# Retention scores in two row tiles of 64 features, by sequence

## The chip, the cores and the metric

The kernel runs on one core of one Trainium2 chip. Its time is the device time of one launch, in microseconds, from the first to the last instruction of the core. All data is float32 apart from one bfloat16 table that the retention layers do not touch.

## The reference

Four blocks follow each other on 8 sequences of 256 tokens with 128 features: a selective scan, a soft decision tree, four retention layers with a feed-forward part each, and a mixture of eight experts. The change is in the retention layers. What one of them computes, cut to its core:

```python
Q = rotate((x @ Wq).reshape(B, S, 8, 16), cos, sin)
K = rotate((x @ Wk).reshape(B, S, 8, 16), cos, -sin)
V = (x @ Wv).reshape(B, S, 8, 16)
att = einsum('bnhd,bmhd->bhnm', Q, K) * Dm      # decay gamma_h ** (n - m), zero for n < m
Y = einsum('bhnm,bmhd->bnhd', att, V)
Y = norm_of_each_head(Y) * gn_s + gn_b
X1 = (swish(x @ Wg) * Y) @ Wo + X
X2 = gelu(layer_norm(X1) @ W1) @ W2 + X1
```

## The kernel before

The 2048 tokens are four groups `g` of 512, two sequences each. A group goes through a layer in some thirty steps (`stats1`, `norm1`, `turn1`, `rotate`, `spread`, `keys`, `scores`, `values`, `gate`, `states`, `mix`, `heads`, ... `ffn_down`). The table `SCHEDULE` gives every step a due time in units of one group's turn. `layer_order()` shifts it by `g`, sorts it, and so merges the steps of the four groups (which are then about one step of the table apart) into one list, `LAYER`. Every engine walks the same list and issues what it has to do for each step, strictly in that order, so the list sets the order of instructions on each engine. The first parts of layer 0 stand in `OPENING`, merged with the tree; the middle is a hardware loop of three turns over `LAYER`, with four groups in each; the last parts of layer 3 stand in `ENDING`, merged with the experts. A step that needs another engine waits on a semaphore. PSUM has eight banks of 128 x 512; `claim` makes TensorE wait until the last reader of a bank is done with it.

The retention is done in chunks of 64 tokens, eight chunks in a group (four in each sequence). Within a chunk the scores of all eight heads come from one matmul: `Ka` holds each chunk's keys twice, once with the even and once with the odd heads' features kept (mask `parity`, 2 x 64 columns, the stationary operand), and `Qp` holds its queries four times, each copy with the 32 features of one pair of heads kept (mask `pair`, 4 x 64 columns, the moving operand). The product is 128 x 256: a row is a parity and a key, a column a pair and a query. Both masked copies are made by ScalarE in step `spread` (L750), out of `Kr` and `Qr`, which GpSimd adds up (L575) from the rotated products of VectorE (L994).

Step `scores` has four parts, two chunks in each. TensorE writes part 0 and 2 into bank 2, part 1 and 3 into bank 3 (L1349); VectorE multiplies a finished bank by the causal mask into `Att` (L1008) and so frees it. Then `states` (L1357, masked on VectorE in L1017, which frees the banks 4 and 5), and `mix` (L1369 for what earlier chunks left behind, L1375 for the chunk itself; the latter writes into four strips of 32 output rows, which are column tiles of the array). `values` (L1330) writes into two strips of 64 output rows.

Lines that the prediction's steps go through, in the order in which they follow each other for TensorE and VectorE within one turn of a group:

- `ffn_down`: TensorE L1146 (16 instructions), VectorE adds to the residual in L1049.
- `stats1`: VectorE L830 and L834, then GpSimd L472 and L474 (the reciprocal root); `norm1`: VectorE L845; `turn1`: TensorE L1139, a transpose.
- `keys`: TensorE L1340. `out_turn`: TensorE L1139. `out`: TensorE L1146 (8 instructions), VectorE L1041.
- `stats2`, `norm2`, `ffn_turn`: the same lines as stats1, norm1 and turn1, for another group.
- `gate`: TensorE L1146, VectorE L999.
- `rotate`: TensorE L1322, four projections of 128 x 512 into the banks 1, 4, 5 and 1, VectorE L994.
- `ffn_up`: TensorE L1401; `heads`: TensorE L1383, VectorE L1023.

A float32 matmul appears in the trace as two matmul instructions, each with its own weight load. So a 128 x 256 score matmul is two instructions, and a part of two chunks is four.

## Time and profile before

| | |
|---|---|
| runs, us | 904.27, 901.36, and one of 2293.99 |
| median, us | 904.27 |
| profiled execution: span, us | 902.2 |
| mean granted TensorE clock over the span | 0.911 |
| TensorE busy | 77% |
| VectorE busy | 79% |
| ScalarE busy | 44% |
| GpSimd busy | 60% |

The profiled execution's span, 902.2 us from the first to the last instruction, lies between the two runs that agree, so nothing that matters lies around it. The shares are means over the whole span: the scan fills roughly its first 390 us, the tree comes next, the retention layers run from about 440 to 790 us, and the experts end it. A row of a view names an engine, a line of the kernel, the tiles written and read, the shape, and how many instructions were merged into it. In square brackets stands how long the engine had been idle just before, and which line of which engine ended that. PEld is TensorE's weight load, which runs beside its matmuls. A matmul's own duration reaches past the moment at which the next may start, so the distance between two starts tells what it costs a busy TensorE.

### The profile page before, as it was taken

Reading aid. Unit: us, or ns where it says so; the run is one execution under the profiler, and the core shown is the slowest. Engines: PE = TensorE matmul, PEld = TensorE weight load, DVE = VectorE, ACT = ScalarE, POOL = GpSimd, SP = SyncE. Lnnn points to the kernel's source line nnn. Section 1 sums busy time; section 2 is a strip of 40 time slices with the busy share of each in tenths; the row PEclk is TensorE's granted clock in tenths of the full one; section 3 lists DMA queues with packets and bytes.
Section 4 is the critical chain, followed back from the end, with each engine's and each line's share of the span. In section 5 each row is a group of like instructions: output and inputs, shape, how many; then the busy total and the mean of one; then the engine's idle time right before and its main releaser. Section 6 shows DMA issues by size and latency. Waiting matters only on the chain. (4 is left out here: it accounts for less than half of the span.)

```text
span 902.2 us, 13308 instructions
## 1 busy us (share of the span) xinstructions
PE 694.0 (77%) x4382; PEld 446.9 (50%) x4384; DVE 710.4 (79%) x1531; ACT 400.5 (44%) x594; POOL 540.6 (60%) x427
## 2 busy tenths in 40 slices
PE   3995666566576665547478999989998999978985
PEld 1442222222222222426266777757776777756764
DVE  4589999997999999674657777757775777677986
ACT  1984333432424332054465555445444444444641
POOL 5125777765767676475647667746775777753322
PEclk9998888998879989857799999989999999998998
DMA  8000000000000000000000000000000000000000
GB/s 289 0 1 0 0 0 0 0 0 0 0 0 0 0 0 1 0 0 1 1 2 1 2 19 11 13 3 19 10 12 3 19 10 12 3 0 1 13 12 24
DMA packets 7015, 10.88 MB, mean 12 GB/s; under 512 B 560, under 2 KB 5296, under 8 KB 6576
## 3 DMA queue, kind: packets, MB, share of 16 engines
q1 hardware_dynamic: 6960, 10.12, 3.4%
q8 instruction: 38, 0.62, 0.3%
q14 instruction: 17, 0.14, 0.0%
HBM read 9.07 MB, written 1.05 MB: 11 GB/s over the span
## 5 line engine op out<-in xcount | busy, mean ns | idle before, releaser
L533 POOL TENSOR_TENSOR arena<-arena 128x1024 f32<-128x1024 f32 x64 | 206.6, 3248 | 87.7 <-DVE arena L916 51.0
L1211 PE MATMUL psum<-arena,Cs 128*128 128x512 f32 x256 | 149.6, 717 | 104.5 <-POOL arena L533 104.5
L916 DVE TENSOR_TENSOR_SCAN arena<-arena 128x1024 f32<-128x1024 f32 x64 | 207.1, 3275 | 0.0
L682 ACT ACTIVATE arena<-arena 128x1020 f32<-128x1020 f32 x64 | 73.2, 1145 | 173.9 <-DVE arena L916 171.1
L1211 PEld LDWEIGHTS psum<-arena,Cs 128*128 128x128 f32 x256 | 53.9, 222 | 177.8 <-POOL arena L533 133.2
L472 POOL TENSOR_TENSOR ve<-mv,eps 128x4 f32<-128x4 f32 x52 | 11.2, 215 | 167.3 <-DVE mv L834 167.3
L580 POOL TENSOR_TENSOR arena<-arena,mhalf 128x32 f32<-128x32 f32 x16 | 86.8, 5426 | 2.0 <-DVE arena L1033 2.0
L750 ACT ACTIVATE arena<-arena,Cs 128x512 f32<-128x512 f32 x96 | 62.2, 713 | 48.2 <-POOL arena L575 48.2
L1146 PE MATMUL psum<-Wl,arena 128*128 128x128 f32 x512 | 72.7, 294 | 5.5 <-ACT arena L777 4.0
L1139 PE MATMUL psum<-Cs,arena 128*128 128x128 f32 x240 | 39.7, 292 | 47.0 <-ACT arena L693 23.3
L911 DVE TENSOR_TENSOR arena<-arena,psum 128x1024 f32<-128x1024 f32 x64 | 74.3, 1200 | 0.6 <-PE psum L1205 0.6
L1146 PEld LDWEIGHTS psum<-Wl,arena 128*128 128x128 f32 x512 | 66.0, 205 | 12.3 <-issue 6.7
L1349 PE MATMUL psum<-arena 128*128 128x256 f32 x256 | 68.8, 392 | 3.5 <-ACT arena L750 3.5
L1023 DVE TENSOR_REDUCE arena<-psum 128x32 f32<-128x512 f32 x16 | 11.0, 690 | 66.5 <-PE psum L1383 66.5
L1322 PE MATMUL psum<-arena,Wl 128*128 128x512 f32 x128 | 59.9, 613 | 0.9 <-issue 0.9
L1139 PEld LDWEIGHTS psum<-Cs,arena 128*128 128x128 f32 x240 | 30.3, 149 | 58.6 <-ACT arena L693 24.6
L474 POOL TENSOR_TENSOR rs<-ve,mhalf 128x4 f32<-128x4 f32 x52 | 52.7, 1013 | 4.1
L994 DVE TENSOR_TENSOR arena<-psum,Cs 128x512 f32<-128x512 f32 x64 | 43.7, 690 | 10.7 <-PE psum L1322 9.6
L575 POOL TENSOR_TENSOR arena<-arena 128x512 f32<-128x512 f32 x32 | 46.0, 1438 | 9.5 <-DVE arena L994 9.5
L1146 PEld LDWEIGHTS psum<-Wd,arena 128*128 128x128 f32 (+1 forms) x320 | 40.5, 195 | 16.2 <-issue 9.2
L1008 DVE TENSOR_TENSOR arena<-psum,Cs 128x512 f32<-128x512 f32 x64 | 43.8, 685 | 5.7 <-PE psum L1349 5.3
L1349 PEld LDWEIGHTS psum<-arena 128*128 128x128 f32 x256 | 44.1, 193 | 8.4 <-ACT arena L750 4.0
(162 smaller groups left out, 1360.3 us busy)
## 6 DMA issues: line engine op xcount, KB each, us to landing
Wl<-wl SPq DMA_DIRECT2D x4, 384.0 KB, 3.1
Wa<-wa SPq DMA_DIRECT2D x1, 1251.0 KB, 6.9
Wd<-wd SPq DMA_DIRECT2D x1, 1100.0 KB, 12.1
X<-x SPq DMA_DIRECT2D x4, 256.0 KB, 7.6
Sel<-sel SPq DMA_DIRECT2D x1, 1024.0 KB, 9.4
Wl<-wl SPq DMA_DIRECT2D x4, 256.0 KB, 3.3
out<-X SPq DMA_DIRECT2D x4, 256.0 KB, 2.3
Wl<-wl SPq DMA_DIRECT2D x4, 192.0 KB, 2.4
```

The costliest lines, as they stand in the source:

```text
L474: pool.tensor_tensor(rs[:, g * GT:(g + 1) * GT], ve[:, g * GT:(g + 1) * GT], mhalf[:, 0:GT], ALU.pow).then_inc(rstd_ready, 1)
L533: pool.tensor_tensor(Hc[:, h], Hs[:, r, h], Crows[:, r], ALU.mult).then_inc(hc_ready, 1)
L580: pool.tensor_tensor(gst[:, cols], gst[:, cols], mhalf[:], ALU.pow).then_inc(rstd_ready, 1)
L682: act.activation(Da[:, h].rearrange(seq, s=S)[:, :, 1:], Dt[:, h, cols].rearrange(seq, s=S)[:, :, 1:], ACT.Exp, scale=Aneg[:, bass.ds(pair ...
L750: ins = act.activation(copies[:, chunks, i * CHUNK:(i + 1) * CHUNK], rows[:, half].rearrange("p (c n) -> p c n", n=CHUNK), ACT.Identity, s ...
L911: dve.tensor_tensor(Dbu[:, h], Dtu[:, h, cols], psum[:, 4 * GC:6 * GC], ALU.mult).then_inc(b_used, 1)
L916: dve.tensor_tensor_scan(Hs[:, r, h], Da[:, h], Dbu[:, h], 0.0, ALU.mult, ALU.add).then_inc(scanned, 1)
L1139: ins = pe.transpose(dst[:, tile(k)], src3[:, g * GT + k, :], ident)
L1146: ins = pe.matmul(dst[:, k * width:(k + 1) * width], r[:, tile(k)], w, start=i == 0, stop=i == len(rows) - 1)
L1211: ins = pe.matmul(bank[2 * h + c][:], ident, Hc[:, h, group(c)], start=False, stop=False, skip_group_check=True)
L1322: pe.matmul(claim(what, k, layer, g), Wl[:, WL["qk"]][:, tile(k)], Ht[:, group(g)], start=True, stop=True).then_inc(proj.sem, 1)
L1349: ins = pe.matmul(bank[2 + part % 2][:, c * 256:(c + 1) * 256], Ka[:, i, :], Qp[:, i, :], start=True, stop=True)
```

## The change

The mask `pair` gets two columns instead of four: a feature belongs to copy 0 or 1 by the parity of its pair number. So `Qp` has two copies of 64 columns, and each copy keeps 32 features in rows 0 to 63 and 32 in rows 64 to 127. The contraction over 128 features is split into two over 64, rows 0 to 63 (t = 0, heads 0 to 3) and rows 64 to 127 (t = 1, heads 4 to 7), each a matmul of 64 rows x 128 stationary columns x 128 moving columns. Tile t writes into bank 2 + t. Step `scores` has two parts instead of four, one for each sequence (four chunks), and a part fills both banks. VectorE masks both banks in one step, with two instructions of 512 columns, each of which writes into 128 of the 256 columns of four chunks of `Att`. The two removed lines of `SCHEDULE` are parts 1 and 3; part 1 now stands where part 2 stood.

```diff
-CS, CS_W = offsets(("ident", P), ("causal", CHUNK), ("same_head", P), ("parity", PARITY), ("pair", PAIR),
+CS, CS_W = offsets(("ident", P), ("causal", CHUNK), ("same_head", P), ("parity", PARITY), ("pair", 2),
...
-    c[:, CS["pair"]] = k[:, None] // (2 * DH) == np.arange(PAIR)
+    c[:, CS["pair"]] = k[:, None] // (2 * DH) % 2 == np.arange(2)
...
-    (1.158, "spread", 1), (1.301, "keys", 0), (1.474, "scores", 0), (1.522, "values", 0), (1.601, "scores", 1),
-    (1.655, "gate", 0), (1.693, "scores", 2), (1.771, "states", 0), (1.831, "scores", 3), (1.937, "mix", 0),
+    (1.158, "spread", 1), (1.301, "keys", 0), (1.474, "scores", 0), (1.522, "values", 0),
+    (1.655, "gate", 0), (1.693, "scores", 1), (1.771, "states", 0), (1.937, "mix", 0),
...
-                        count = (PARITY, PAIR)[part]
+                        count = (PARITY, 2)[part]
...
-                        dve.wait_ge(*scores.at(layer, g, part + 1))
-                        if part == 0:
-                            dve.wait_ge(*added.at(layer, g - 1))
-                        by_query = "p (c q) -> p c q"
-                        mask = Cs[:, CS["causal"]].unsqueeze(1).broadcast_to((P, 2 * PAIR, CHUNK))
-                        att = Att[:, 2 * part:2 * part + 2, :].rearrange("p c n -> p (c n)").rearrange(by_query, q=CHUNK)
-                        dve.tensor_tensor(att, bank[2 + part % 2].rearrange(by_query, q=CHUNK), mask, ALU.mult).then_inc(masked.sem, 1)
+                        by_query = "p (c j q) -> p c j q"
+                        mask = Cs[:, CS["causal"]].unsqueeze(1).unsqueeze(1).broadcast_to((P, SEQ_CHUNKS, 2, CHUNK))
+                        for t in range(2):
+                            dve.wait_ge(*scores.at(layer, g, 2 * part + t + 1))
+                            if part == t == 0:
+                                dve.wait_ge(*added.at(layer, g - 1))
+                            att = Att[:, SEQ_CHUNKS * part:SEQ_CHUNKS * (part + 1), 2 * CHUNK * t:2 * CHUNK * (t + 1)]
+                            dve.tensor_tensor(att.rearrange("p c (j q) -> p c j q", q=CHUNK),
+                                              bank[2 + t].rearrange(by_query, j=2, q=CHUNK), mask, ALU.mult).then_inc(masked.sem, 1)
...
-                        pe.wait_ge(*masked.at(layer, g, part - 1))
-                        for c in range(2):
-                            i = chunk0 + 2 * part + c
-                            ins = pe.matmul(bank[2 + part % 2][:, c * 256:(c + 1) * 256], Ka[:, i, :], Qp[:, i, :], start=True, stop=True)
-                        ins.then_inc(scores.sem, 1)
+                        pe.wait_ge(*masked.at(layer, g, 2 * part))
+                        for c in range(SEQ_CHUNKS):
+                            i = chunk0 + SEQ_CHUNKS * part + c
+                            for t in range(2):
+                                rows = slice(64 * t, 64 * (t + 1))
+                                ins = pe.matmul(bank[2 + t][:, tile(c)], Ka[rows, i, :], Qp[rows, i, :], start=True, stop=True)
+                                if c == SEQ_CHUNKS - 1:
+                                    ins.then_inc(scores.sem, 1)
```

The change moves instructions at three places of a group's turn in the loop. A row is a line of the kernel, the operation, the tiles written and read, the output's shape, and how many stand in a row (one matmul here is two instructions of the trace); REGISTER_ALU rows compute the thresholds of waits. The lines of the changed kernel are up to five higher: L1353 is the score matmul, L1009 its mask, L1043 the `out` addition, L1019 the mask of `states`.

On TensorE, from `out_turn` to `states`, before:

```order
L1139 MATMUL psum<-Cs,arena 128x128 x4
L1349 MATMUL psum<-arena 128x256 x2
L1146 MATMUL psum<-Wl,arena 128x128 x4
L1301 REGISTER_ALU
L1330 MATMUL psum<-Wl,arena 64x64 x16
L1349 MATMUL psum<-arena 128x256 x2
L1139 MATMUL psum<-Cs,arena 128x128 x4
L1301 REGISTER_ALU
L1146 MATMUL psum<-Wl,arena 128x128 x4
L1349 MATMUL psum<-arena 128x256 x2
L1357 MATMUL psum<-arena 128x128 x6
L1349 MATMUL psum<-arena 128x256 x2
```

The same stretch of TensorE, changed:

```order
L1141 MATMUL psum<-Cs,arena 128x128 x4
L1353 MATMUL psum<-arena 128x128 x8
L1148 MATMUL psum<-Wl,arena 128x128 x4
L1303 REGISTER_ALU
L1332 MATMUL psum<-Wl,arena 64x64 x16
L1141 MATMUL psum<-Cs,arena 128x128 x4
L1303 REGISTER_ALU
L1148 MATMUL psum<-Wl,arena 128x128 x4
L1353 MATMUL psum<-arena 128x128 x8
L1362 MATMUL psum<-arena 128x128 x6
```

Four score steps of two matmuls became two of eight, one before `out` and one between `gate` and `states`.

On VectorE, from the addition after `ffn_down` to `norm1`, before:

```order
L1049 TENSOR_TENSOR arena<-psum,arena 128x512
L830 BN_STATS st<-arena 128x6 x4
L130 REGISTER_ALU
L832 MEMSET scratch 128x1
L834 BN_AGGR mv<-st 128x2 x4
L1004 REGISTER_ALU
L1008 TENSOR_TENSOR arena<-psum,Cs 128x512
L1041 TENSOR_TENSOR arena<-psum,arena 128x512
L842 REGISTER_ALU
L845 TENSOR_SCALAR arena<-arena,mv,rs 128x128 x4
```

The same stretch of VectorE, changed:

```order
L1051 TENSOR_TENSOR arena<-psum,arena 128x512
L830 BN_STATS st<-arena 128x6 x4
L130 REGISTER_ALU
L832 MEMSET scratch 128x1
L834 BN_AGGR mv<-st 128x2 x4
L1007 REGISTER_ALU
L1009 TENSOR_TENSOR arena<-psum,Cs 128x4x128 x2
L1043 TENSOR_TENSOR arena<-psum,arena 128x512
L842 REGISTER_ALU
L845 TENSOR_SCALAR arena<-arena,mv,rs 128x128 x4
```

Two masks instead of one now stand ahead of the `out` addition and of `norm1`.

On VectorE, later in the same turn, from the end of `var` to the masks of `states`, before:

```order
L1033 TENSOR_SCALAR arena<-arena 128x32
L1008 TENSOR_TENSOR arena<-psum,Cs 128x512
L842 REGISTER_ALU
L845 TENSOR_SCALAR arena<-arena,mv,rs 128x128 x4
L999 SCALAR_TENSOR_TENSOR arena<-arena,psum 128x512
L1008 TENSOR_TENSOR arena<-psum,Cs 128x512
L1012 REGISTER_ALU
L1017 TENSOR_TENSOR arena<-psum,Cs 128x384
L1012 REGISTER_ALU
L1017 TENSOR_TENSOR arena<-psum,Cs 128x384
L1008 TENSOR_TENSOR arena<-psum,Cs 128x512
```

And changed:

```order
L1035 TENSOR_SCALAR arena<-arena 128x32
L842 REGISTER_ALU
L845 TENSOR_SCALAR arena<-arena,mv,rs 128x128 x4
L999 SCALAR_TENSOR_TENSOR arena<-arena,psum 128x512
L1009 TENSOR_TENSOR arena<-psum,Cs 128x4x128 x2
L1014 REGISTER_ALU
L1019 TENSOR_TENSOR arena<-psum,Cs 128x384
L1014 REGISTER_ALU
L1019 TENSOR_TENSOR arena<-psum,Cs 128x384
```

The mask ahead of `norm2` is gone, and the one behind the masks of `states` has moved ahead of them.

## Rows read from the trace of the kernel before

**Rows 1.** The page: busy time of each engine, share of the span, instructions

```profile
PE 694.0 (77%) x4382; PEld 446.9 (50%) x4384; DVE 710.4 (79%) x1531; ACT 400.5 (44%) x594; POOL 540.6 (60%) x427
```

**Rows 2.** Busy time by stretch: length, PE, PEld, DVE, ACT, POOL, then granted clock

```profile
470.00:500.00 30.00, 25.10 (x262) 20.29 (x251) 21.60 (x70) 17.15 (x31) 17.44 (x17) 0.94 0.01 2
512.00:590.00 78.00, 76.76 (x724) 61.15 (x725) 61.14 (x178) 40.01 (x68) 52.33 (x37) 1.00 0.04 13
```

**Rows 3.** Timeline, TensorE, one group's turn in the loop: start us, us

```profile
514.80 0.60 PE L1139 MATMUL psum<-Cs,arena 128*128 128x128 f32 x4
...
515.24 1.03 PE L1349 MATMUL psum<-arena 128*128 128x256 f32 x4
...
516.10 1.14 PE L1146 MATMUL psum<-Wl,arena 128*128 128x128 f32 x8
...
517.18 1.15 PE L1330 MATMUL psum<-Wl,arena 128*64 128x64 f32 x32
...
518.26 1.13 PE L1349 MATMUL psum<-arena 128*128 128x256 f32 x4
...
519.23 0.60 PE L1139 MATMUL psum<-Cs,arena 128*128 128x128 f32 x4
...
521.42 1.50 PE L1357 MATMUL psum<-arena 128*128 128x128 f32 x12
...
522.76 1.03 PE L1349 MATMUL psum<-arena 128*128 128x256 f32 x4
...
524.06 3.63 PE L1322 MATMUL psum<-arena,Wl 128*128 128x512 f32 x8
...
527.53 0.88 PE L1369 MATMUL psum<-arena 128*128 128x192 f32 x6
...
528.34 0.66 PE L1375 MATMUL psum<-arena 128*32 128x64 f32 x32
...
528.92 0.98 PE L1369 MATMUL psum<-arena 128*128 128x192 f32 x6
```

**Rows 4.** Timeline, VectorE, the same turn

```profile
514.35 0.69 DVE L1049 TENSOR_TENSOR arena<-psum,arena 128x512 f32<-128x512 f32 x1 [0.91 <-PE psum L1146]
...
516.39 0.69 DVE L1008 TENSOR_TENSOR arena<-psum,Cs 128x512 f32<-128x512 f32 x1
...
517.28 0.69 DVE L1041 TENSOR_TENSOR arena<-psum,arena 128x512 f32<-128x512 f32 x1 [0.20 <-PE psum L1146]
517.89 1.10 DVE L845 TENSOR_SCALAR arena<-arena,mv,rs 128x128 f32<-128x128 f32 x4
...
519.91 0.28 DVE L834 BATCH_NORM_AGGREGATE mv<-st 128x2 f32<-128x6 f32 x3
...
521.60 1.11 DVE L845 TENSOR_SCALAR arena<-arena,mv,rs 128x128 f32<-128x128 f32 x4
...
523.82 1.01 DVE L1017 TENSOR_TENSOR arena<-psum,Cs 128x384 f32<-128x384 f32 x2
...
532.88 0.69 DVE L1023 TENSOR_REDUCE arena<-psum 128x32 f32<-128x512 f32 x1 [3.86 <-PE psum L1383]
...
535.25 0.69 DVE L1049 TENSOR_TENSOR arena<-psum,arena 128x512 f32<-128x512 f32 x1 [0.41 <-PE psum L1146]
```

**Rows 5.** Timeline, GpSimd's root for `norm2`, and TensorE's load for bank 4

```profile
520.55 1.01 POOL L474 TENSOR_TENSOR rs<-ve,mhalf 128x4 f32<-128x4 f32 x1
...
524.53 0.19 PEld L1322 LDWEIGHTS psum<-arena,Wl 128*128 128x128 f32 x1 [0.24 <-DVE arena L1017]
```

**Rows 6.** Timeline, first scores of two groups in the opening

```profile
454.81 1.63 PE L1349 MATMUL psum<-arena 128*128 128x256 f32 x4 [2.37 <-ACT arena L750]
...
473.39 1.13 PE L1349 MATMUL psum<-arena 128*128 128x256 f32 x4 [1.14 <-ACT arena L750]
```

**Rows 7.** Timeline, `mix` of the last group in the ending

```profile
785.95 0.95 PE L1369 MATMUL psum<-arena 128*128 128x192 f32 x6 [0.86 <-DVE arena L1017]
```

**Rows 8.** The page's group of ScalarE's masked copies: busy us, mean ns

```profile
L750 ACT ACTIVATE arena<-arena,Cs 128x512 f32<-128x512 f32 x96 | 62.2, 713 | 48.2 <-POOL arena L575 48.2
```

More of the change, by code:

```diff
@@ L72 @@
 WL, WL_W = offsets(("qk", 4 * P), ("v", P), ("g", P), ("wo", P), ("gn", 2 * P), ("w1", 2 * P), ("w2", 2 * P))
-CS, CS_W = offsets(("ident", P), ("causal", CHUNK), ("same_head", P), ("parity", PARITY), ("pair", PAIR),
+CS, CS_W = offsets(("ident", P), ("causal", CHUNK), ("same_head", P), ("parity", PARITY), ("pair", 2),
                    ("tq", 2 * S), ("tk", 2 * S), ("rank", EXPERTS))
 PER_LAYER_VECTOR = 2 * G * (3 * GT - 1) + 3 * G
-PER_LAYER_SCALAR = G * (1 + (PARITY - 1) + (PAIR - 1))
+PER_LAYER_SCALAR = G * (1 + (PARITY - 1) + 1)
 PER_LAYER_POOL = 2 * G + 2 * G
@@ L317, in four_blocks @@
         gst = take(G * 96)
-        Qp = take(2 * CHUNKS * PAIR * CHUNK).rearrange("p (c n) -> p c n", n=PAIR * CHUNK)
+        Qp = take(2 * CHUNKS * 2 * CHUNK).rearrange("p (c n) -> p c n", n=2 * CHUNK)
         Ka = take(2 * CHUNKS * P).rearrange("p (c n) -> p c n", n=P)
```

## The prediction

> **What bounds the kernel now.** I read the page first: over the whole span VectorE and TensorE are both busy for over three quarters [rows 1], which names no bound, since scan, tree, layers and experts are averaged. So I asked for busy time by stretch. In the loop, from 512 to 590 us, TensorE is busy for 76.76 of 78 us at full clock (1.00, the 2.4 GHz level), VectorE for 61.14, GpSimd for 52.33, ScalarE for 40.01 [rows 2]. The timeline then shows the turn of one group, which repeats every 20.90 us, from one addition behind `ffn_down` to the next (514.35 to 535.25) [rows 4]; the three loop turns hold 12 of them. TensorE's steps follow each other almost without a hole, so TensorE is the bound. But how far behind is the next engine? In VectorE's rows I look at what TensorE needs from it. `norm1` starts at 517.89 and runs 1.10, so it ends at 518.99; `turn1`, which transposes its result, starts at 519.23 [rows 3, 4]. That is a slack of 0.2. And the masks of `states` free bank 4 at about 524.35 (half of the two instructions that start at 523.82); TensorE loads the weights for it at 524.53, and the matmul itself could start at 524.93, behind the first projection (524.06 and two of eight instructions in 3.47 us, 0.434 each) [rows 3 to 5]. Counted to the load, that is 0.4 of slack. From 514.35 on VectorE waits a mere 0.20 before it has delivered both. So two chains run side by side around the same cycle: TensorE's own work, and VectorE from `ffn_down` to the masks of `states`, behind which come the rest of `rotate`, `mix`, `ffn_up`, `heads` and `ffn_down` on TensorE again. VectorE's 3.86 us of idle before `heads` [rows 4] is no reserve: it lies behind that delivery, where VectorE waits for TensorE.
>
> **What TensorE saves.** Before, a part of two chunks costs 0.86 (515.24 to 516.10), four of them 3.45 in a turn [rows 3]. A 128-column instruction with fresh weights costs 0.112 (12 in 1.34, 521.42 to 522.76) [rows 3]. After the change a part is 16 such instructions. If the two row tiles run at the same time, they take 8 slots, 0.89; if not, 16 slots, 1.79. No row shows row tiles. The nearest are the column tiles: 32 instructions of 64 columns, half a slot of 0.056 each, would take 1.79 one by one, but take 0.58 in four strips (528.34 to 528.92) and 1.08 in two (517.18 to 518.26) [rows 3], that is 8 and 16 half slots with 0.13 and 0.18 to get out. Getting in costs 0.19: the 8 instructions of `out` ahead of the two-strip stretch take 1.08 instead of 0.89 (516.10 to 517.18) [rows 3]. So the strips run in parallel, and I take the same for row tiles, weight loads included, with 0.35 for in and out. Two parts then cost 2 x (0.89 + 0.35) = 2.48 instead of 3.45, and TensorE has 0.97 less to do in a turn.
>
> The Trainium skill (TensorE: Matmul & The Clock Gate, LDWEIGHTS) says that a weight load costs its columns and that fewer rows don't shorten it. So the change doubles the weight-load work, and if the loads of the two tiles went one behind the other, the 16 slots would be the cost: by that rule alone the sum would be the one of the serial rival below. The strips' 0.58 [rows 3] speaks for parallel loads, in column tiles.
>
> **What the other engines save.** ScalarE makes two copies of 0.713 fewer in every group [rows 8], 1.43. In the loop nothing waits for it. In the opening TensorE waits for these copies with the first scores of two groups, 2.37 and 1.14 [rows 6]. The first wait gets 1.43 shorter. The second goes, but VectorE then has its second mask in front (0.61, below), which leaves about 0.5. I take 2.0 gained, between 0 and 2.6.
>
> **What VectorE's order costs.** Its masks are four instructions of 512 columns as before; I leave their time at 0.69, and count 0.61 for one in a row with others, the distance from the `out` addition to `norm1` (517.28 to 517.89) [rows 4]. The output in four pieces and the mask with one dimension more are not in the trace; other broadcast forms take the same, so I bound this at 0 to 0.1 for each.
>
> What changes is where they stand. Step by step for the turn in the rows:
> - The first part must be complete for the mask of tile 0. It starts at 515.24, gets in (0.19), its seventh slot has passed after 0.78, and its last instruction takes 0.27 to land (0.11 and the 0.16 by which a 128-column row reaches past the next start: 521.42 + 1.50 against 522.76 [rows 3]), and VectorE starts 0.04 later, as with `out` (517.24, 517.28) [rows 3, 4]. That is 516.52, against 516.39 now, when VectorE did not wait at all: +0.13.
> - Two masks instead of one stand ahead of the `out` addition: 516.52 + 1.22 = 517.74 instead of 517.28. The 0.20 that VectorE waited there for `out` is used up; `out` itself is finished at about 517.6. So +0.46, and the same for `norm1`, which ends at 519.45. TensorE, done with `values` by about 518.7, waits some 0.8 for `turn1`. Behind that wait are queued `gate`, the second scores and `states`.
> - `stats2` is 0.46 later. From its last aggregate (519.91 + 0.28) to `norm2` (521.60) pass 1.41, which GpSimd's root takes (it ends at 521.56) [rows 4, 5]. The mask that stood there is gone, but the root is no faster: VectorE now idles where it masked. `norm2` stays 0.46 late; nothing is won back.
> - Between `gate` and the masks of `states` stand two masks instead of one: +0.61. The masks of `states` start 1.07 late, and bank 4 is free at 525.42 instead of 524.35.
> - TensorE loads the weights at 525.60 (0.18 behind, as now) and has nothing left to hide the 0.19 of the load: the second projection can start between 525.60 and 525.79, against 524.93 now. I take 0.77 later, between 0.67 and 0.86. The banks 5 and 1 are free in time, half a microsecond and 1.2 us behind bank 4, while a projection takes 0.87.
>
> All that follows, up to the next `ffn_down`, is TensorE's own work in the same order, so the turn takes 20.90 + 0.77 = 21.67. The saved 0.97 and these 0.77 stand as waits of TensorE ahead of `turn1` and inside `rotate`. In 12 turns: +9.2. In the ending `mix` of the last group already waits 0.86 for the masks of `states` [rows 7], with no slack, so there up to 1.07 more; I take 0.7, since a later step waits on other chains too.
>
> Idle TensorE could lose its clock: in the opening it was busy 25.10 of 30 us at a mean clock of 0.94, in the loop 76.76 of 78 at 1.00 [rows 2]. With 1.7 us idle in 21.7 it stays well above the opening; I count nothing, and up to 3 us above.
>
> **Sum.** 9.2 - 2.0 + 0.7 = 7.9 on the profiled span of 902.2, 910.1. The median of the runs shown is 904.27, 2.1 above that span, so I forecast **912**. With a turn between 0.5 and 1.1 longer (masks 0 to 0.1 slower, in and out 0.1 off) and the bounds of opening and ending, this case alone runs from 907 to 918. About 2% of the time, 18 us, is what a measurement of this kernel can tell from no change.
>
> **Rivals.**
> - TensorE stays the bound, because VectorE's masks are ready earlier than I count or `norm1` is not as tight: then the 0.97 are gained in all 16 groups, 15.5 us, 889; with in and out at no cost 3.45 - 1.79 = 1.66 each, 26.6 us, 878. For it speaks TensorE's 98% in the loop [rows 2]; against it the 0.2 and 0.4 of slack that two masks moved ahead must use up. The Trainium skill (TensorEngine Tiling (Array Packing), Theoretical Speedup) promises up to 2x for a contraction of 64, which would be that case; no row shows row tiles. 0.13.
> - The row tiles do not overlap, so the change does not do what it says: 16 slots a part. Tile 0 is complete six slots, 0.67, later, VectorE waits 0.8 at the first mask, and the turn grows by 0.77 + 0.68 = 1.45. 12 turns 17.4, the opening then +0.5 (TensorE has 0.83 more per group, against the 2.0), the ending 1.4: 923.6, over 2% slower from the point at which a turn grows by 1.4. For it: doubled weight loads through one array; against it: the strips. 0.17.
> - In between: the chain binds, but TensorE's earlier steps give it back, so a turn changes by less than 0.4 either way: 896 to 907. 0.12.
>
> **How the numbers follow.** The forecast has 0.58. The range of 897 to 925 takes in it, the case in between and nearly all of the serial case (0.84 together). Faster by over 2% (below 886) needs the first rival with cheap switching, 0.04. Slower by over 2% (above 922) is most of the serial case and a little of the forecast's upper tail, 0.13. Within 2% 0.83.
>
> **What would show it.** In the changed profile: score instructions in pairs some 0.11 apart (right) or each 0.11 behind the last (serial rival); TensorE idle ahead of the `turn1` transpose with `norm1` as its releaser, and inside `rotate` with the masks of `states`; VectorE idle ahead of `norm2` behind GpSimd's root; a turn of about 21.7. If a turn is 20 or less, my chain through VectorE was no bound; if the masks of 512 columns take much over 0.69, the new output form is what I got wrong; if the granted clock in the loop drops below 0.97, the idle time cost more than itself.

## The result and the profile after

The changed kernel takes 908.91 us (median; 907.78 to 911.76), the kernel before 902.82 beside it. The ratio is 1.0078, with a 95% interval of 1.0053 to 1.0103: slower by about 0.8%, and the interval leaves out 1. The profiled execution has a span of 905.9, the one before 902.2.

I read the profile after in the order in which I read the one before. First the page's engine line, then busy time by stretch (length, PE, PEld, DVE, ACT, POOL, granted clock), to be held against [rows 1, 2]:

```profile
PE 679.2 (75%) x4640; PEld 429.4 (47%) x4640; DVE 709.2 (78%) x1531; ACT 381.1 (42%) x562; POOL 541.0 (60%) x427
```

```profile
470.00:500.00 30.00, 23.86 (x274) 19.10 (x272) 22.70 (x76) 13.14 (x23) 20.57 (x17) 0.94 0.00 1
512.00:590.00 78.00, 71.53 (x765) 54.75 (x765) 58.99 (x175) 33.10 (x56) 52.38 (x36) 1.00 0.05 13
```

TensorE has more instructions and less busy time: in the loop 71.53 of 78 us instead of 76.76, at the same full clock. And yet the kernel is slower. So where does TensorE stand idle? The timeline of TensorE, for the first turn of the loop, which answers to [rows 3, 5]:

```profile
511.47 0.60 PE L1141 MATMUL psum<-Cs,arena 128*128 128x128 f32 x4
512.00 1.16 PE L1353 MATMUL psum<-arena 64*128 64x128 f32 x16
513.09 1.16 PE L1148 MATMUL psum<-Wl,arena 128*128 128x128 f32 x8
...
516.24 0.66 PE L1141 MATMUL psum<-Cs,arena 128*128 128x128 f32 x4 [0.92 <-DVE arena L845]
...
522.21 0.30 PEld L1324 LDWEIGHTS psum<-arena,Wl 128*128 128x128 f32 x2 [0.69 <-DVE arena L1019]
...
524.89 0.88 PE L1374 MATMUL psum<-arena 128*128 128x192 f32 x6
```

And VectorE in the same turn, against [rows 4]:

```profile
511.01 0.69 DVE L1051 TENSOR_TENSOR arena<-psum,arena 128x512 f32<-128x512 f32 x1 [0.92 <-PE psum L1148]
...
513.28 1.29 DVE L1009 TENSOR_TENSOR arena<-psum,Cs 128x512 f32<-128x512 f32 x2 [0.25 <-PE psum L1353]
...
514.48 0.68 DVE L1043 TENSOR_TENSOR arena<-psum,arena 128x512 f32<-128x512 f32 x1
515.08 1.11 DVE L845 TENSOR_SCALAR arena<-arena,mv,rs 128x128 f32<-128x128 f32 x4
...
518.79 1.11 DVE L845 TENSOR_SCALAR arena<-arena,mv,rs 128x128 f32<-128x128 f32 x4 [0.61 <-POOL rs L474]
...
520.41 1.28 DVE L1009 TENSOR_TENSOR arena<-psum,Cs 128x512 f32<-128x512 f32 x2
521.61 1.01 DVE L1019 TENSOR_TENSOR arena<-psum,Cs 128x384 f32<-128x384 f32 x2
...
532.62 0.69 DVE L1051 TENSOR_TENSOR arena<-psum,arena 128x512 f32<-128x512 f32 x1 [0.41 <-PE psum L1148]
```

The turn, from one `ffn_down` addition to the next, is 21.61 (511.01 to 532.62) where it was 20.90. The steps can be set side by side, each counted from the addition that opens the turn:

| step | before | predicted | after |
|---|---|---|---|
| first mask starts | 2.04 | 2.17 | 2.27 |
| `out` addition | 2.93 | 3.39 | 3.47 |
| `norm1` on VectorE | 3.54 | 4.00 | 4.07 |
| `turn1` on TensorE | 4.88 | about 5.2 | 5.23 |
| `norm2` | 7.25 | 7.71 | 7.78 |
| masks of `states` | 9.47 | 10.54 | 10.60 |
| load behind bank 4 | 10.18 | 11.25 | 11.20 |
| `mix` on TensorE | 13.18 | 13.95 | 13.88 |
| next addition | 20.90 | 21.67 | 21.61 |

Three waits show the cause: TensorE's 0.92 ahead of `turn1`, released by `norm1`; the 0.69 of the weight load inside `rotate`, released by the masks of `states`; and VectorE's 0.61 behind the root. Before, the load's wait was 0.24 [rows 5], and the other two were too small to be listed. This first turn has a further 0.40 of TensorE ahead of `rotate`, with no releaser in the profile. The third turn does not have it and is as long (21.61); there the wait inside `rotate` stands on the matmuls themselves:

```profile
565.43 2.84 PE L1324 MATMUL psum<-arena,Wl 128*128 128x512 f32 x6 [0.48 <-DVE arena L1019]
```

Then the groups of the masks and of the copies by line (busy, mean ns, idle before), against [rows 8]:

```profile
L1009 DVE TENSOR_TENSOR arena<-psum,Cs 128x512 f32<-128x512 f32 x64 | 41.1, 684 | 6.7 <-PE psum L1353 6.7
L750 ACT ACTIVATE arena<-arena,Cs 128x512 f32<-128x512 f32 x64 | 42.6, 714 | 55.5 <-POOL arena L575 55.5
```

To divide the difference of the spans, 3.7, I took the first addition and the thirteenth (twelve turns). The thirteenth, before and after, in VectorE's timeline:

```profile
775.65 0.69 DVE L1049 TENSOR_TENSOR arena<-psum,arena 128x512 f32<-128x512 f32 x1 [0.34 <-PE psum L1146]
```

```profile
781.47 0.69 DVE L1051 TENSOR_TENSOR arena<-psum,arena 128x512 f32<-128x512 f32 x1 [0.34 <-PE psum L1148]
```

Up to the first addition -3.3 (511.01 against 514.35), in twelve turns +9.2 (270.46 against 261.30), behind them -2.1. The profiled execution was the fastest of the four. Each profile is of one execution, so differences of a microsecond outside the loop are less certain than the turn, which repeats.

### The profile page after: what moved, and what is told of

It is laid out like the page before. It is cut to its first block and busy times, and to the rows that moved or that the text cites. A ratio compares the mean times of both kernels' runs of the same rounds, so it can differ in the third digit from the quotient of the medians.

```text
span 905.9 us, 13784 instructions
## 1 busy us (share of the span) xinstructions
PE 679.2 (75%) x4640; PEld 429.4 (47%) x4640; DVE 709.2 (78%) x1531; ACT 381.1 (42%) x562; POOL 541.0 (60%) x427
## 5 line engine op out<-in xcount | busy, mean ns | idle before, releaser
L1148 PE MATMUL psum<-Wl,arena 128*128 128x128 f32 x512 | 69.9, 286 | 5.5 <-ACT arena L777 4.0
L1324 PE MATMUL psum<-arena,Wl 128*128 128x512 f32 x128 | 63.2, 624 | 6.7 <-DVE arena L1019 4.8
L1148 PEld LDWEIGHTS psum<-Wl,arena 128*128 128x128 f32 x512 | 62.7, 196 | 10.9 <-issue 6.7
L750 ACT ACTIVATE arena<-arena,Cs 128x512 f32<-128x512 f32 x64 | 42.6, 714 | 55.5 <-POOL arena L575 55.5
L994 DVE TENSOR_TENSOR arena<-psum,Cs 128x512 f32<-128x512 f32 x64 | 44.1, 690 | 12.2 <-PE psum L1324 11.2
L845 DVE TENSOR_SCALAR arena<-arena,mv,rs 128x128 f32<-128x128 f32 x160 | 44.3, 342 | 11.5 <-POOL rs L474 11.5
L830 DVE BATCH_NORM_STATS2 st<-arena 128x6 f32<-128x128 f32 x208 | 45.1, 279 | 3.2 <-ACT arena L693 2.3
L1009 DVE TENSOR_TENSOR arena<-psum,Cs 128x512 f32<-128x512 f32 x64 | 41.1, 684 | 6.7 <-PE psum L1353 6.7
```

What stands on the lines that cost most here:

```text
L830: own.put(dve.bn_stats(st3[:, t, :], src3[:, t, :]))
L1148: ins = pe.matmul(dst[:, k * width:(k + 1) * width], r[:, tile(k)], w, start=i == 0, stop=i == len(rows) - 1)
L1324: pe.matmul(claim(what, k, layer, g), Wl[:, WL["qk"]][:, tile(k)], Ht[:, group(g)], start=True, stop=True).then_inc(proj.sem, 1)
```

## The experiments

The theory was the prediction's: VectorE's chain, lengthened by masks that stand further ahead, sets the turn, and what TensorE saves is idle time. The rivals were that the row tiles themselves cost time, that ScalarE's copies matter, or that another chain is just as late.

| kernel | turn, us | twelve turns | median, us | before beside it | ratio, 95% interval |
|---|---|---|---|---|---|
| before | 20.87 | 261.3 | 902.82 | | |
| the change | 21.61 | 270.5 | 908.91 | 902.82 | 1.0078 (1.0053 to 1.0103) |
| e1_masks_behind_states | 20.95 | 263.2 | 902.14 | 902.88 | 0.9982 (0.9967 to 0.9998) |
| e2_tiles_in_turn | 21.96 | 274.9 | 916.58 | 902.88 | 1.0138 (1.0113 to 1.0163) |
| e3_four_copies | 21.60 | 270.5 | 911.88 | 902.88 | 1.0085 (1.0057 to 1.0113) |
| e4_before_paired | 21.86 | 272.2 | 918.56 | 902.88 | 1.0165 (1.0141 to 1.0189) |
| e5_masks_spread | 20.94 | 261.8 | 904.08 | 903.50 | 1.0010 (0.9999 to 1.0020) |
| e6_part0_only | 21.49 | 266.1 | 907.75 | 903.50 | 1.0073 (1.0049 to 1.0097) |
| e7_reordered_tiles | 20.79 | 260.8 | 900.95 | 902.84 | 0.9975 (0.9957 to 0.9992) |
| e8_reordered_before | 21.96 | 275.0 | 920.28 | 902.84 | 1.0183 (1.0155 to 1.0212) |
| e9_turn1_ahead | 20.39 | 255.5 | 898.19 | 904.36 | 0.9927 (0.9915 to 0.9939) |
| e10_before_turn1_ahead | 21.17 | 265.4 | 908.95 | 904.02 | 1.0057 (1.0042 to 1.0073) |

The turn is the usual distance between two `ffn_down` additions inside the loop.

**e1_masks_behind_states.** The changed kernel, with the masks of the second part moved on VectorE behind the masks of `states`; TensorE's order is as in the change.

```diff
-    (1.655, "gate", 0), (1.693, "scores", 1), (1.771, "states", 0), (1.937, "mix", 0),
+    (1.655, "gate", 0), (1.693, "scores", 1), (1.771, "states", 0), (1.800, "mask", 1), (1.937, "mix", 0),
...
-                    if what == "scores":
+                    if (what, part) in (("scores", 0), ("mask", 1)):
```

> Row tiles as in the changed kernel, but VectorE masks the second part behind the masks of states instead of ahead of them; TensorE's order is unchanged. Theory A (VectorE's order sets the turn): the masks of states start about 1.2 us earlier, the second projection no longer waits, and a turn falls from 21.6 to about 20.9 us (20.8 to 21.1, since rotate's fourth projection may now wait 0.1 for VectorE); 12 turns give 8 us, so about 901 us, a little under the kernel before. Theory B (the loss comes from TensorE itself: getting in and out of row tiles, or banks 2 and 3 that no longer alternate): the turn stays at 21.6, about 909 us.

The turn fell from 21.61 to 20.95. The timeline of one turn (addition at 533.65):

```profile
538.88 0.66 PE L1141 MATMUL psum<-Cs,arena 128*128 128x128 f32 x4 [0.91 <-DVE arena L845]
...
542.89 0.60 PE L1141 MATMUL psum<-Cs,arena 128*128 128x128 f32 x4
543.05 1.01 DVE L1019 TENSOR_TENSOR arena<-psum,Cs 128x384 f32<-128x384 f32 x2
543.33 3.71 PE L1324 MATMUL psum<-arena,Wl 128*128 128x512 f32 x8
```

The masks of `states` start 9.40 behind the addition and `rotate` runs through in 3.71. So two masks of 0.6 in that place made 0.66 of the change's 0.7. (The kernel before has one mask there, so e1 goes a step further than back.) The wait ahead of `turn1` is still there, 0.91, and from it on TensorE has no listed wait up to `rotate`: that is the next bound.

**e2_tiles_in_turn.** All four chunks of tile 0 first, then those of tile 1.

```diff
-                        for c in range(SEQ_CHUNKS):
-                            i = chunk0 + SEQ_CHUNKS * part + c
-                            for t in range(2):
+                        for t in range(2):
+                            for c in range(SEQ_CHUNKS):
+                                i = chunk0 + SEQ_CHUNKS * part + c
```

> The changed kernel with the four chunks of tile 0 first and then the four of tile 1, so that consecutive matmuls are of one tile and little can overlap. Theory A: tile 0 is complete at the same time as now, tile 1 about 0.9 us later, the out addition waits for out (0.6 to 0.7 us late), all else follows; a turn grows from 21.6 to about 22.25, in all about 917 us. If TensorE's work were the bound, both parts would show: 1.8 us a turn, about 930 us. If TensorE overlaps the tiles in this order too: 909 us, and instructions still in pairs.

The timeline shows the part and what follows it on TensorE, and the addition of `out`:

```profile
537.39 1.71 PE L1353 MATMUL psum<-arena 64*128 64x128 f32 x16
...
539.03 1.16 PE L1148 MATMUL psum<-Wl,arena 128*128 128x128 f32 x8
...
540.22 0.69 DVE L1043 TENSOR_TENSOR arena<-psum,arena 128x512 f32<-128x512 f32 x1 [0.27 <-PE psum L1148]
```

A part now takes 1.64 (537.39 to 539.03) instead of 1.09 (512.00 to 513.09), with the same sixteen instructions. By their single starts in the trace, the sixteen of the change go in eight pairs, 0.007 us apart within a pair and 0.112 from pair to pair (0.21 from the first pair to the second); here only three pairs run together, and the other ten start some 0.11 apart. So the row tiles do run in parallel, if the program alternates between them. The first mask starts 2.27 behind the addition, as in the change, because tile 0 is done just as soon; the turn of 21.96 comes by `out`, for which VectorE now waits 0.27, so that its addition starts 3.82 behind the other instead of 3.47. A turn of 22.25 was expected: the mechanism came, but half as large, since the tiles still overlap in part.

**e3_four_copies.** ScalarE makes four copies again, two of which nobody reads.

```diff
...
-                        count = (PARITY, 2)[part]
+                        count = (PARITY, 4)[part]
...
```

> The changed kernel, but ScalarE makes four masked copies of the queries again; the two extra ones are read by nobody. Theory A: the loop's turn stays at 21.6 (ScalarE has time there), and the opening gives back what the two copies won, 2.0 us (0.5 to 3.3): about 911 us, with the first score instructions of the first group about 1.4 us later. Rival: the opening's gain is TensorE's shorter scores, and nothing changes (909 us).

The turn is the same, 21.60. The first scores in the opening, in TensorE's timeline of the change and then of this kernel:

```profile
443.88 5.56 PE L1324 MATMUL psum<-arena,Wl 128*128 128x512 f32 x8 [0.92 <-issue]
...
453.02 1.16 PE L1353 MATMUL psum<-arena 64*128 64x128 f32 x16 [0.94 <-ACT arena L750]
```

```profile
445.48 6.06 PE L1324 MATMUL psum<-arena,Wl 128*128 128x512 f32 x8 [0.92 <-issue]
...
456.33 1.39 PE L1353 MATMUL psum<-arena 64*128 64x128 f32 x16 [2.65 <-ACT arena L750]
...
475.45 1.16 PE L1353 MATMUL psum<-arena 64*128 64x128 f32 x16 [1.14 <-ACT arena L750]
```

Both waits of [rows 6] are back, 2.65 and 1.14. From the first projection to the first scores it takes 10.85 instead of 9.14. In the loop the copies cost nothing. What they cost in all, 0.0007 of the ratio, lies within the intervals, so the 2.0 expected is not shown in the time. In the profiles the first addition comes 6.0 later than in the change (517.05 against 511.01), but not all of that can be the copies: 1.6 of it stands ahead of the first projection, before any copy is made. 1.7 comes up to the first scores, and 2.7 behind them, where the mean granted clock was 0.92 (456.33 to 517.05) against 0.97 in the change (453.02 to 511.01).

**e4_before_paired.** The kernel before, full rows and four parts, with the parts put next to each other so that VectorE's masks stand where the change puts them.

```diff
-    (1.158, "spread", 1), (1.301, "keys", 0), (1.474, "scores", 0), (1.522, "values", 0), (1.601, "scores", 1),
-    (1.655, "gate", 0), (1.693, "scores", 2), (1.771, "states", 0), (1.831, "scores", 3), (1.937, "mix", 0),
+    (1.158, "spread", 1), (1.301, "keys", 0), (1.474, "scores", 0), (1.522, "values", 0), (1.475, "scores", 1),
+    (1.655, "gate", 0), (1.693, "scores", 2), (1.771, "states", 0), (1.694, "scores", 3), (1.937, "mix", 0),
```

> The kernel before (128-row scores, four copies), with only the order changed: parts 0 and 1 stand together ahead of out, parts 2 and 3 together between gate and states, so VectorE's masks stand where the changed kernel has them. Theory A: the out addition is 0.9 us later (two masks ahead, and out itself 0.86 later on TensorE), the masks of states 1.5 us later, and a turn grows from 20.87 to about 22.1; 12 turns give 15 us, about 918 us. Theory B (order does not matter, TensorE's sum of work does): no change, 903 us.

Without any row tile the turn grows to 21.86, with the waits of the change (addition at 539.96):

```profile
543.68 0.69 DVE L1041 TENSOR_TENSOR arena<-psum,arena 128x512 f32<-128x512 f32 x1 [0.20 <-PE psum L1146]
...
545.44 0.66 PE L1139 MATMUL psum<-Cs,arena 128*128 128x128 f32 x4 [0.72 <-DVE arena L845]
...
547.99 1.11 DVE L845 TENSOR_SCALAR arena<-arena,mv,rs 128x128 f32<-128x128 f32 x4 [0.62 <-POOL rs L474]
...
550.33 3.92 PE L1322 MATMUL psum<-arena,Wl 128*128 128x512 f32 x8
```

So the order, of the parts on TensorE and of their masks on VectorE, costs 1.0 in a turn (1.2 was expected), and the row tiles give back 0.25 of it: `out` comes sooner behind a shorter part, and its addition starts at 3.47 in the turn instead of 3.72.

**e5_masks_spread and e6_part0_only.** Here the second mask of the first part goes behind `stats2`, where VectorE waits for the root; e5 has it beside the edit of e1 (its diff), e6 alone (there the second part's masks stay in `scores` 1).

```diff
-    (1.158, "spread", 1), (1.301, "keys", 0), (1.474, "scores", 0), (1.522, "values", 0),
+    (1.158, "spread", 1), (1.301, "keys", 0), (1.474, "scores", 0), (1.522, "values", 0), (1.550, "mask", 0),
...
-                    if what == "scores":
+                    tiles = {("scores", 0): (0,), ("mask", 0): (1,), ("mask", 1): (0, 1)}.get((what, part), ())
+                    if tiles:
...
-                        for t in range(2):
+                        for t in tiles:
```

> Row tiles, and VectorE's masks moved out of both hot places: the second mask of part 0 stands between stats2 and var, where VectorE idled 0.6 us behind GpSimd's root, and part 1's masks stand behind those of states. Theory A: norm1, turn1 and norm2 start about 0.6 us earlier than with part 1's masks moved alone, but the second scores now wait for the moved mask, so states, ffn_turn and rotate come only 0.26 earlier: a turn of about 20.7 us (20.95 with part 1 moved alone), 3 us less in all, about 899 us, ratio to the kernel before 0.995. Theory B (a turn of 20.9 is TensorE's own limit, since its steps before it was 20.87 long): no change from 902.

> Only the second mask of part 0 is moved between stats2 and var; part 1's masks stay ahead of those of states, as in the changed kernel. Theory A: the masks of states come 0.6 us earlier than in the changed kernel, the second projection about 0.5, so a turn of 21.1 us (21.0 to 21.2) instead of 21.6, about 903 us. If only the place ahead of the masks of states mattered: 21.6 and 909 us.

Both fell short: 20.94 and 21.49 where 20.7 and 21.1 were expected. The timeline of e5 (addition at 534.26):

```profile
537.53 0.69 DVE L1044 TENSOR_TENSOR arena<-psum,arena 128x512 f32<-128x512 f32 x1 [0.32 <-PE psum L1149]
...
539.30 0.66 PE L1142 MATMUL psum<-Cs,arena 128*128 128x128 f32 x4 [0.72 <-DVE arena L845]
...
541.08 1.16 PE L1354 MATMUL psum<-arena 64*128 64x128 f32 x16 [0.22 <-DVE arena L1010]
```

Of the 0.6 that the mask took ahead of the `out` addition, 0.32 is now a wait for `out` itself, so `turn1` comes 0.19 sooner; and the second scores wait 0.22 for the moved mask, which frees their bank. The gain is spent two steps on. In e6 the masks of the second part still stand ahead of those of `states`:

```profile
543.69 1.02 PE L1325 MATMUL psum<-arena,Wl 128*128 128x512 f32 x2
544.40 1.01 DVE L1020 TENSOR_TENSOR arena<-psum,Cs 128x384 f32<-128x384 f32 x2
544.99 2.84 PE L1325 MATMUL psum<-arena,Wl 128*128 128x512 f32 x6 [0.28 <-DVE arena L1020]
```

So of the two places at which the change puts a mask further ahead, the one ahead of the masks of `states` decides (0.66 for moving it, 0.12 for moving the other).

**e7_reordered_tiles and e8_reordered_before.** To take the wait ahead of `turn1` away, other work of TensorE has to stand there: `norm1` goes behind `stats2`, the second scores, `gate` and `states` go ahead of `turn1`. e7 is the change with the edit of e1 and that order (its diff); e8 is the kernel before with it, its four parts at 1.474, 1.560, 1.610 and 1.630.

```diff
-    (0.292, "stats1", 0), (0.531, "norm1", 0), (0.641, "turn1", 0), (0.845, "rotate", 0), (0.931, "spread", 0),
+    (0.292, "stats1", 0), (0.550, "norm1", 0), (0.641, "turn1", 0), (0.845, "rotate", 0), (0.931, "spread", 0),
...
-    (1.655, "gate", 0), (1.693, "scores", 1), (1.771, "states", 0), (1.937, "mix", 0),
+    (1.600, "gate", 0), (1.530, "scores", 1), (1.620, "states", 0), (1.800, "mask", 1), (1.937, "mix", 0),
...
-    (3.180, "scale", 0), (3.323, "out_turn", 0), (3.494, "out", 0), (3.533, "stats2", 0), (3.645, "norm2", 0),
+    (3.180, "scale", 0), (3.323, "out_turn", 0), (3.494, "out", 0), (3.533, "stats2", 0), (3.590, "norm2", 0),
```

> Row tiles with the list rearranged where the traces showed waits: VectorE does stats2 ahead of norm1, so that norm1 fills the time of GpSimd's root; TensorE does the second scores, gate and states ahead of turn1, in the time in which it waited for norm1; part 1's masks stand behind those of states. Theory A (the turn is the longest chain through VectorE, the root and TensorE, and TensorE's 1.27 us saved can be used once VectorE's order allows it): rotate starts about 0.7 us earlier in the turn than with part 1's masks moved alone, a turn of about 20.3 us, about 895 us, ratio to before 0.99. Theory B (20.9 is a floor of something else): 902 to 904 us.

> The kernel before (128-row scores, four parts) with the same rearrangement of its list. Theory A: TensorE's own work (20.9 us of it in a turn) stays the bound, so 20.8 to 20.9 a turn and 902 to 904 us: the rearrangement alone gives nothing. If the rearrangement itself were the gain, this kernel would fall to the same 895 us.

Both expectations were too good by 0.5 and 1.1 in a turn. The timeline of e7 shows why:

```profile
540.67 0.60 PE L1141 MATMUL psum<-Cs,arena 128*128 128x128 f32 x4
...
541.31 0.78 ACT L728 ACTIVATE arena<-psum,Lnc 128x512 f32<-128x512 f32 x1 [1.18 <-PE psum L1141]
...
542.14 0.66 PE L1141 MATMUL psum<-Cs,arena 128*128 128x128 f32 x4 [0.87 <-ACT arena L728]
```

`turn1` and `ffn_turn` both write bank 0. Next to each other, the second waits 0.87 until ScalarE has copied the first one out. e8 has the same wait.

**e9_turn1_ahead.** e7 with `turn1` between `gate` and `states`.

```diff
-    (0.292, "stats1", 0), (0.550, "norm1", 0), (0.641, "turn1", 0), (0.845, "rotate", 0), (0.931, "spread", 0),
+    (0.292, "stats1", 0), (0.550, "norm1", 0), (0.610, "turn1", 0), (0.845, "rotate", 0), (0.931, "spread", 0),
```

> The order of e7_reordered_tiles with the transposes of norm1 (turn1) between gate and states instead of behind states, so that ScalarE's copy of bank 0 (0.78) lies beside the matmuls of states. Theory (a chain of waits sets the turn, and the 0.87 wait of ffn_turn on that copy was its last link): the wait goes, rotate starts about 0.5 earlier, and the turn falls from 20.79 to about 20.3; 12 turns give 6, so 895 and a ratio near 0.991. Rival (some other chain is just as late, so removing one wait uncovers the next): 899 to 902, ratio 0.996 to 0.999, with a turn of 20.7 to 20.8 and a new wait of some 0.4 to 0.9 elsewhere. Second rival: turn1 now waits for norm1 itself, with states queued behind it, and the turn gets longer, 21 or more, 904 and up.

The timeline of one turn (addition at 551.54) has no listed wait left between that addition and `ffn_down`'s 0.33 at its end:

```profile
558.07 0.66 PE L1141 MATMUL psum<-Cs,arena 128*128 128x128 f32 x4
558.56 1.50 PE L1362 MATMUL psum<-arena 128*128 128x128 f32 x12
...
558.76 0.78 ACT L728 ACTIVATE arena<-psum,Lnc 128x512 f32<-128x512 f32 x1
...
559.99 0.65 PE L1141 MATMUL psum<-Cs,arena 128*128 128x128 f32 x4
...
569.84 2.05 PE L1148 MATMUL psum<-Wl,arena 128*128 128x128 f32 x16 [0.33 <-ACT arena L777]
```

The turn is 20.39 where about 20.3 was expected, and the kernel is faster than before: 0.9927 (0.991 was expected), or 6.2 us. It is the fastest version of this study.

**e10_before_turn1_ahead.** Is that the order alone? The kernel before, in the order of e9 (the diff is against e8).

```diff
-    (0.292, "stats1", 0), (0.550, "norm1", 0), (0.641, "turn1", 0), (0.845, "rotate", 0), (0.931, "spread", 0),
+    (0.292, "stats1", 0), (0.550, "norm1", 0), (0.605, "turn1", 0), (0.845, "rotate", 0), (0.931, "spread", 0),
```

> The kernel before (four parts, full rows) in the order that e9_turn1_ahead gave the row tiles: e8_reordered_before with turn1 between gate and the third scores. Theory (the order of e9 needs the time that the tiles save on TensorE; here TensorE is busy in all but 0.3 to 0.5 of a turn and can't get below about 20.5): the 0.87 wait of ffn_turn goes, the turn falls from 21.96 to about 20.6 to 21.1, 900 to 907, ratio 0.997 to 1.005, so no gain over before. Rival (the order alone gives the gain of e9 and the tiles nothing): turn 20.4, 898, ratio 0.993.

It is slower than before, 1.0057, with a turn of 21.17, just above the 20.6 to 21.1 expected. Four parts cannot stand in quite the places of two: one mask still stands ahead of those of `states` here, and none in e9. But TensorE's only listed wait in a turn is the 0.33 ahead of `ffn_down`, so that mask is not what holds it. Neither half gives the gain: the order alone +0.3 in a turn, the change alone +0.7, both together -0.5. No run has row tiles in the old four parts, so the tiles by themselves, without merged parts, are not measured.

## Why the prediction was right

It said 912, with 897 to 925, and within 2% of before; 908.91 was measured. The mechanism and the turn in the loop came as worked out. That the total is so near is partly luck: on the profiled spans the sum was 7.9 and the measured difference 3.7, with all of the error in the opening and the ending; and the median that the forecast started from, 904.27, was 1.5 above the one measured beside the change. Nor is 2% the least that can be told from no change, as the prediction has it: the interval is a quarter of a percent to either side. Point by point:

- **The bound.** That two chains run side by side in the loop, with 0.2 and 0.4 of slack, holds. TensorE was busy 98% and had 1.1 less to do, and the turn still grew. The Trainium skill (TensorEngine Tiling (Array Packing), PSUM Bottleneck) says that tiling speeds up TensorE but not the reading of PSUM. The trace agrees: a mask takes 684 ns as it did (0.69 [rows 4]). What decided is its place.
- **What TensorE saves.** I took 0.35 for in and out. Measured are 1.09 for a part, and 0.09 more ahead of it (511.47 to 512.00 for four transposes, that took 0.44 [rows 3]). A part costs 1.18 instead of 1.24, and two save 1.09 instead of 0.97. (The sum counts four parts of 0.86 before; the second, behind the strips of `values`, took 0.97, 518.26 to 519.23 [rows 3]. With it 1.2 is saved.) This term was off by 0.1 to 0.2, and nothing hung on it.
- **VectorE's order.** The table of steps above follows the working to 0.1 everywhere. The first mask came 0.10 later than predicted, because the last score instruction of tile 0 (start 512.88, 0.27 long) lands 0.13 ahead of it and not 0.04; the turn of 21.61 is 0.06 shorter than predicted. e1 and e4 show that this order is the cause: with the masks of the second part out of the way a turn gets 0.66 of the 0.7 back; put into the kernel before, the order costs 1.0. What the step sizes hid is the weight of the two places: they add up along the chain (0.46 and 0.61), but taken away one at a time they give 0.12 and 0.66.
- **Twelve turns.** Predicted +9.2, measured +9.2. It is not quite twelve times the same: the ten turns inside the loop and behind it grow by 0.6 to 0.7 each, where 0.77 was worked out, and the two over the loop's edges by 0.6 and 1.6. That the sum agrees to a tenth is luck.
- **The opening.** Predicted -2.0, measured -3.3. The first wait for copies is shorter by 1.43 as worked out (2.37 to 0.94), and the second is gone altogether, where I had left 0.5. Those two make 2.6; 0.4 more stands ahead of the first projection (443.88 against 444.25), where the change does nothing yet. The last 0.4 isn't settled. In the five other kernels with alternating tiles and two copies (e1, e5, e6, e7, e9) the first addition lies between 509.95 and 512.93, with orders that differ too, and the granted clock differs: from the first scores to the first addition its mean was 0.94 before (454.81 to 514.35) and 0.97 after (453.02 to 511.01).
- **The ending.** Predicted +0.7, measured -2.1, so the sign was wrong there. The step was right and the path was not. `mix` of the last group does wait longer for the masks of `states`, 2.72 instead of 0.86 [rows 7], and starts 1.04 later behind the thirteenth addition (11.34 instead of 10.30; up to 1.07 was worked out):

```profile
792.81 1.73 PE L1374 MATMUL psum<-arena 128*128 128x192 f32 x6 [2.72 <-DVE arena L1019]
```

  But TensorE then waits again, for VectorE's L845 ahead of the next transposes, and this wait takes up most of the delay and what the half clock, below, costs ahead of it. Before and then after:

```profile
795.95 0.66 PE L1139 MATMUL psum<-Cs,arena 128*128 128x128 f32 x4 [4.61 <-DVE arena L845]
796.44 3.44 PE L1146 MATMUL psum<-Wl,arena 128*128 128x128 f32 x16
```

```profile
802.22 0.65 PE L1141 MATMUL psum<-Cs,arena 128*128 128x128 f32 x4 [1.10 <-DVE arena L845]
802.72 1.95 PE L1148 MATMUL psum<-Wl,arena 128*128 128x128 f32 x16
```

  The wait of 4.61 shrinks to 1.10, and the transposes start 0.45 later behind the thirteenth addition (20.75 instead of 20.30). The sixteen matmuls behind them take 1.95 instead of 3.44, because a stretch in which the granted clock is half lay on them before, and lies on `mix` in the change, ahead of that wait. By stretch, before and then after (length, PE, PEld, DVE, ACT, POOL, clock):

```profile
796.60:800.00 3.40, 3.40 (x20) 3.40 (x18) 0.87 (x3) 1.87 (x2) 0.00 (x0) 0.50 0.00 0
```

```profile
792.40:799.20 6.80, 6.39 (x78) 5.33 (x79) 3.81 (x14) 0.58 (x1) 5.26 (x5) 0.50 0.01 2
```

  So the fourteenth addition comes 1.04 sooner behind the thirteenth (23.23 instead of 24.27). The next two distances are 0.62 and 0.45 shorter, and behind the sixteenth addition nothing differs (51.6 in both). What moved the half-clock stretches is open. e3, which has the same list as the change, takes 72.80 for the three distances, the change 72.85 and the kernel before 74.96; no run separated the order from the clock there.
- **The rivals.** The one without overlap falls by the pairs and by e2. With the slots one behind the other a part would take more than the 1.64 that it takes with three pairs left. So the rule on weight loads that the prediction weighed doesn't add up over the two tiles: their loads go side by side, as the Trainium skill says on another page (TensorEngine Tiling (Array Packing), Key Properties). The rival in which TensorE stays the bound falls by the turn, and so does the case in between, which wanted a turn within 0.4 of the old one. Only in e9, with the waits removed, does the saved time show, and not all of the 1.09: a turn is 0.5 shorter than before, and 0.8 shorter than in e10, which has nearly the order of e9 with full rows.
- **The clock.** In the loop it stayed at 1.00 with TensorE busy 71.53 of 78.

## What to carry to other kernels

When an engine is busy 98%, see how much slack the next chain has before you make the first one faster: here 0.2 and 0.4 us decided, and the sum step by step along the other engine's queue gave the turn to 0.06. A change that merges steps also moves their consumers in an in-order queue; what that costs can be tried by itself, with the old arithmetic in the new order (e4) and the new arithmetic with the consumers moved out of the way (e1). The gain of a faster step may need a new order that is a loss without it, so neither is judged alone; and a step moved next to one that uses the same buffer waits for that buffer's reader.

## What the runs showed of the hardware

- Two row tiles of 64 x 128 in float32 run side by side, weight loads included, and a pair costs what one full-row instruction of 128 columns does, 0.112; the two loads of a pair also start 0.007 apart, and each takes 0.19. The time depends on the order of issue: 1.09 for a part if the tiles alternate, 1.64 if one follows the other. In the latter the second tile's first instruction starts beside the fifth of the first tile's eight, and the eighth in the program (which signals the end of tile 0, 538.27) is the eleventh to start. The Trainium skill (TensorE: Matmul & The Clock Gate, The mechanism) has some 4 ns between starts on different tiles, and lets matmuls start and end strictly in program order. The 7 ns of a pair are of that size; the order of the starts isn't kept here, across two row tiles that write different banks, and the measurement decides.
- Going in and out costs 0.29 in a part (1.18 against eight slots of 0.112): 0.09 ahead of the first pair, 0.10 between the first pair and the second, 0.10 behind the last. The Trainium skill (TensorEngine Tiling (Array Packing), Key Properties) says that a change of tiling mode drains TensorE, with no figure. The trace agrees in that there is a cost at these places and gives this one; that draining makes all of it was not tested.
- VectorE's output in four pieces of 128 columns and a mask broadcast over two dimensions instead of one cost nothing: a mask takes 684 ns, and 0.69 us before [rows 4].
